# A three-layer interaction network (CIN) on one core: four tiles held in a PSUM bank, layer 2 per slab, and h spread by SBUF to SBUF transfers

## The chip, the cores and the metric

The kernel runs on one core of a Trainium2 chip. The metric is the time of one execution on the device in microseconds. Five engines take part: TensorE (PE) multiplies matrices into PSUM, VectorE (DVE) does the elementwise products, ScalarE (ACT) rounds, copies and applies the relu, GpSimd (POOL) subtracts, SyncE (SP) issues the transfers (DMA). Each runs its own program in order and waits for the others on semaphores.

## The reference

For 2048 samples x of 32 fields by 32 columns:

```python
def _cin(x, Ws, bs):
    h = x
    for i, (W, b) in enumerate(zip(Ws, bs)):
        O = W.shape[0]
        H = h.shape[1]
        z = jnp.einsum('bhd,bmd,ohm->bod', h, x, W.reshape(O, H, F))
        z = jax.nn.relu(z + b[None, :, None])
        if i < n_layers - 1:
            half = O // 2
            h, direct = (z[:, :half, :], z[:, half:, :])
        else:
            direct = z
        directs.append(direct)
    out = jnp.concatenate(directs, axis=1)
    return jnp.sum(out, axis=-1)
```

Layers 0 and 1 have 128 outputs each, of which 64 go on as h and 64 are summed over the columns; layer 2 has one output. All is float32. The output is 2048 x 129.

## The kernel before

**Tiling.** A chunk is 16 samples, 512 columns (sample and column d). There are 128 chunks; four of them are a slab, and all engines unroll a slab and loop over slabs (`chunks`). x is first copied to DRAM as rows by field, twice one below the other (`x_rows`, a slab at a time), so that a window of rows is x with its fields rotated.

**Layer 0** (`layer0`). A field pair product h*m is symmetric, so 16 rotations and a half do: DVE multiplies `xps` (x repeated four times, in PSUM) with four tiles of rotated x (`xlo`) into `prod0`, and TensorE takes four full-precision passes. The rotation by 16 is made for a whole slab at once: `prod16` = `xa` * `xb`, rounded (`prod16r`), the lower half of the partitions replaced by what rounding lost, and taken in two passes.

**Layer 1** (`layer1`). h (64 rows) lies twice in the 128 partitions of `ha`, and with its quarters exchanged in those of `hb`; each is multiplied with eight tiles of rotated x, four in `xlo` and four in `xhi`. The sixteen tiles come in five units (`UNITS`): DVE makes `prod1` (L590), ACT rounds it to `prodh` (L465), and POOL, or DVE for one unit of four tiles, subtracts to get what rounding lost, `prodl` (L213). TensorE takes three rounded passes a tile: high by high weights, low by high, high by low (`unit`, L378).

**h.** ACT writes `ha` in two pieces of 64 rows (L476) and `hb` in four pieces of 32 rows (L481), straight from the bank z0, and the summed half to `direct` (L486).

**Layer 2.** ACT writes layer 1's h to `h2` (L503), TensorE multiplies by W2 (`layer2_u`), DVE multiplies with `xq` (L603), TensorE sums over the fields (`layer2_sum`), ACT keeps `zlast` (L511); all this chunk by chunk.

**Order.** Each engine's order is written out by hand in its `step`: DVE makes layer 0 of chunk c + 1, then the five products of chunk c, its subtraction, then layer 2 and the sum of chunk c - 2. SyncE (`load`) waits until `xps` has been taken over, then issues xhi of two chunks back in its count, xlo, x and xq. The pairs and the next slab's copy come once a slab. PSUM has eight banks: z0, two for z1, two for ha, hb, xps and uz.

## Time and profile before

| | |
|---|---|
| time, median of 3 runs | 2247.89 us (2240.66 to 2249.98) |
| time of the profiled execution | 2247.25 us |
| its span | 2245.4 us |
| granted TensorE clock, mean | 0.984 |
| DMA | 346.82 MB, mean 154 GB/s |
| DMA queue of SP | 69.0% of 16 engines |

The span runs from the first to the last instruction in the trace. Four engines are busy for 86% to 93% of it; the rows on them stand below. "busy" of a matmul is modelled and its records overlap, so the distance between starts says more than a record's own length.

### The profile page before, as it was taken

How to read it: one execution, taken by the hardware profiler on the slowest of the kernel's cores; microseconds unless marked ns; L12 is line 12 of the kernel's file. 1: busy time of each engine (PE TensorE's matmuls, PEld its weight loads, DVE VectorE, ACT ScalarE, POOL GpSimd, SP SyncE). 2: the span in 40 equal slices, each digit the busy share in tenths (PEclk: the TensorE clock that was granted, in tenths of full speed). 3: DMA queues.
4: the chain of work that ended last, by engine and by line, in shares of the span. 5: the costliest groups of instructions: out<-in, count | busy, mean ns of one | idle time of the engine just before them, and what ended most of it. 6: DMA issues, size and time to landing. Idle time of an engine off the chain costs nothing.

```text
span 2245.4 us, 29995 instructions
## 1 busy us (share of the span) xinstructions
PE 2073.1 (92%) x8240; PEld 1454.1 (65%) x8240; DVE 2098.1 (93%) x1239; ACT 1920.1 (86%) x2602; POOL 2005.8 (89%) x780
## 2 busy tenths in 40 slices
PE   4899999999999999999999999999999999999997
PEld 2566666666666666666666766666666666666666
DVE  5889999999999999999999999999999999999996
ACT  3888898888998888998888988888989889988895
POOL 1889999889999899998999999999989899988997
PEclk8999999999999999999999999999999999999998
DMA  7677677667766776776776776776776677677661
GB/s 166 136 160 159 155 164 158 153 149 158 166 156 153 161 158 147 169 157 150 165 160 156 168 156 150 164 162 155 164 157 154 153 157 168 154 157 162 145 151 41
DMA packets 323502, 346.82 MB, mean 154 GB/s; under 512 B 150688, under 2 KB 167072, under 8 KB 323360
## 3 DMA queue, kind: packets, MB, share of 16 engines
q1 hardware_dynamic: 322608, 345.07, 69.0%
q10 hardware_dynamic: 880, 1.59, 0.2%
q8 instruction: 6, 0.10, 0.0%
q14 instruction: 8, 0.07, 0.0%
HBM read 345.52 MB, written 17.83 MB: 162 GB/s over the span
## 4 chain that ended last, share of the span: by engine, by line
SPq 31%; DMA 22%; ACT 15%; issue 14%; PE 11%; POOL 6%; DVE 1%; ACTq 0%; DVEq 0%; POOLq 0%
DMA x<-x_rows 17%; SPq L224 11%; ACT prodh L465 8%; SPq L268 8%; PE z L378 7%; SPq L250 6%; POOL prodl L213 6%; SPq L239 4%; DMA xhi<-x_rows 4%; PE z L367 3%; ACT ha L476 2%; ACT xps L437 2%; DMA x_rows<-in_r_x_dram 1%; ACT hb L481 1%; ACT direct L486 1%
## 5 line engine op out<-in xcount | busy, mean ns | idle before, releaser
L213 POOL TENSOR_TENSOR prodl<-prod,prodh 128x1024 fp32r<-128x1024 f32 x768 | 2004.6, 2647 | 222.0 <-ACT prodh L465 221.9
L465 ACT CAST prodh<-prod 128x1024 fp32r<-128x1024 f32 x1024 | 1022.3, 1047 | 116.7 <-DVE prod L590 72.3
L378 PE MATMUL z<-prodh,w1Th 128*128 128x512 f32 x2048 | 836.6, 409 | 17.0 <-POOL prodl L213 16.9
L378 PE MATMUL z<-prodl,w1Th 128*128 128x512 f32 x2048 | 805.7, 393 | 0.0
L378 PE MATMUL z<-prodh,w1Tl 128*128 128x512 f32 x2048 | 805.6, 393 | 0.0
L367 PE MATMUL z<-prod,w0T 128*128 128x512 f32 x1024 | 471.4, 604 | 46.9 <-ACT direct L486 45.5
L378 PEld LDWEIGHTS z<-prodh,w1Th 128*128 128x128 f32 x2048 | 388.0, 189 | 132.0 <-POOL prodl L213 31.6
L378 PEld LDWEIGHTS z<-prodh,w1Tl 128*128 128x128 f32 x2048 | 388.1, 189 | 86.1
L378 PEld LDWEIGHTS z<-prodl,w1Th 128*128 128x128 f32 x2048 | 389.1, 190 | 71.8
L213 DVE TENSOR_TENSOR prodl<-prod,prodh 128x2048 fp32r<-128x2048 f32 x128 | 417.8, 3264 | 3.1 <-ACT prodh L465 3.1
L590 DVE TENSOR_TENSOR prod<-ha,xhi 128x2048 f32<-128x2048 f32 x128 | 292.0, 2281 | 84.3 <-issue 83.5
L367 PEld LDWEIGHTS z<-prod,w0T 128*128 128x128 f32 x1024 | 196.2, 194 | 255.4 <-issue 227.6
L481 ACT ACTIVATE hb<-z,biases_and_qsel 32x512 f32<-32x512 f32 x512 | 329.8, 644 | 8.1
L590 DVE TENSOR_TENSOR prod<-hb,xhi 128x1024 f32<-128x1024 f32 x256 | 300.2, 1212 | 3.0 <-POOL prodl L213 3.0
L579 DVE TENSOR_TENSOR prod<-xps,xlo 128x2048 f32<-128x2048 f32 x128 | 291.6, 2278 | 11.8 <-ACT xps L437 11.8
L590 DVE TENSOR_TENSOR prod<-ha,xlo 128x2048 f32<-128x2048 f32 x128 | 291.6, 2278 | 0.9 <-ACT ha L476 0.9
L590 DVE TENSOR_TENSOR prod<-hb,xlo 128x2048 f32<-128x2048 f32 x128 | 291.6, 2278 | 0.0
L437 ACT COPY xps<-x 128x512 f32<-128x512 f32 x128 | 75.7, 591 | 140.9 <-DMA x<-x_rows 139.3
L476 ACT ACTIVATE ha<-z,biases_and_qsel 64x512 f32<-64x512 f32 x256 | 165.7, 647 | 1.7
L503 ACT ACTIVATE h<-z,biases_and_qsel 64x256 f32<-64x256 f32 x256 | 120.0, 469 | 13.4 <-PE z L378 8.6
L407 PE MATMUL uz<-biases_and_qsel,v 128*128 128x4 f32 x256 | 42.3, 236 | 79.9 <-DVE v L603 79.9
L407 PEld LDWEIGHTS uz<-biases_and_qsel,v 128*128 128x128 f32 x256 | 44.0, 190 | 109.7 <-DVE v L603 104.2
(53 smaller groups left out, 831.2 us busy)
## 6 DMA issues: line engine op xcount, KB each, us to landing
xlo<-x_rows SPq DMA_DIRECT2D x512, 256.0 KB
xhi<-x_rows SPq DMA_DIRECT2D x512, 256.0 KB, 4.7
x<-x_rows SPq DMA_DIRECT2D x128, 256.0 KB
x_rows<-in_r_x_dram SPq DMA_DIRECT2D x62, 256.0 KB, 10.4
xa<-x_rows SPq DMA_DIRECT2D x64, 128.0 KB
xb<-x_rows SPq DMA_DIRECT2D x64, 128.0 KB
xq<-x_rows SPq DMA_DIRECT2D x256, 32.0 KB
...
```

The lines of the kernel that those rows point to most:

```text
L213: return eng.tensor_tensor(prodl[:, part, :], prod1[:, part, :], prodh[:, part, :].bitcast(F32), ALU.subtract)
L224: sp.dma_start(slab_rows(i)[F * half:F * half + F], slab_in[i]).then_inc(s_slab, 16)
L250: sp.dma_start(xhi[Q * q:Q * q + Q, k, :, :], windows(xrows[4 * T0 + q:4 * T0 + q + F, bass.ds(c * C, C)])).then_inc(s_xhi[k], 16)
L268: sp.dma_start(xq[2 * Q * j:2 * Q * j + 2 * Q, k, :], cols[j]).then_inc(s_xq[k], 16)
L367: nc.tensor.matmul(z0[:, :], w0T[:, t, :], prod0[:, t, :], start=(t == 0), stop=False)
L378: mm = nc.tensor.matmul(z, w, p, start=first and t == FIRST[n] and m == 0, stop=last and t == FIRST[n + 1] - 1 and m == len(passes) - 1)
L437: nc.scalar.copy(xps[:, :], x4[:, :]).then_inc(s_xps, 1)
L465: nc.scalar.copy(prodh[:, part, :], prod1[:, part, :]).then_inc(s_hi[n], 1)
L476: last = nc.scalar.activation(h1[0][k % 2][H * half:H * half + H, :], z0[0:H, :], RELU, bias=b0s[0:H, :])
L481: last = nc.scalar.activation(h1[1][k % 2][Q * q:Q * q + Q, :], z0[s:s + Q, :], RELU, bias=b0s[s:s + Q, :])
L579: nc.vector.tensor_tensor(prod0[:, :, :], xps[:, :].unsqueeze(1).broadcast_to([P, T0, C]), xlo[:, k, :, :], ALU.mult).then_inc(s_p0, 1)
L590: nc.vector.tensor_tensor(prod1[:, tiles(n), :], h1[ab][k % 2][:, :].unsqueeze(1).broadcast_to([P, count, C]), rotated_x(k, t0, count), AL ...
```

## The change

Layer 1's sixteen tiles come in other units: P and R of four tiles (xhi, with ha and hb), Q and S of two (xlo), and A, B, C, D of one tile each (xlo). A to D are not written to SBUF: DVE multiplies into the one PSUM bank `dp` (`mult_dp`), ACT rounds from there (`cast_dp`), DVE subtracts from there (`low_dp`), and the next of the four may then use the bank. POOL subtracts P, Q, R, S, and also makes the pair product and its rounding loss, which DVE did.

W0 and b0 are loaded with their halves exchanged, so z0's rows 64 to 127 are h. ACT writes all 128 rows of z0 to `direct` in one piece (`out0`), copies h from there twice to `ha` (`copy_ha`); three transfers from SBUF to SBUF (`spread_hb`) put its quarters exchanged into `hbs`, and ACT copies `hbs` to the bank `hb` in one piece (`copy_hb`). `ha` has one bank where it had two.

Layer 2 is done once per slab: h2 holds four chunks, u takes two passes of 512 columns, DVE one product of 512 columns, the sum takes one pass with `qsel` as weights and gives 4 rows of 512; DVE sums over the columns (`reduce2`), and a small transfer by way of DRAM puts the results in place. SyncE's loads are in another order: x of chunk c + 3, the spread of chunk c + 1, xhi of c + 2, xlo of c + 4.

```diff
-    NU = len(UNITS)
-    FIRST = [sum(u[2] for u in UNITS[:n]) for n in range(NU + 1)]
-    MADE = [0, 2, 1, 3, 4]
-    TAKEN = [0, 2, 1, 3, 4]
+
+    assert F == Q and D == Q and O == P and NC == P
+
+    FIRST = {"P": 0, "R": 4, "Q": 8, "S": 10, "A": 12, "B": 13, "C": 14, "D": 15}
+    COUNT = {"P": 4, "R": 4, "Q": 2, "S": 2, "A": 1, "B": 1, "C": 1, "D": 1}
+    TILE0 = {"P": 4, "R": 4, "Q": 2, "S": 2, "A": 0, "B": 1, "C": 0, "D": 1}
+    SIDE = {"P": 0, "R": 1, "Q": 0, "S": 1, "A": 0, "B": 0, "C": 1, "D": 1}
+    LOWS = {"P": 2, "R": 2, "Q": 1, "S": 1, "A": 1, "B": 1, "C": 1, "D": 1}
...
         z0 = ps("z0", [P, C])
         z1 = [ps(f"z1_{i}", [P, C]) for i in range(2)]
-
-        h1 = [[ps("ha_0", [P, C]), ps("ha_1", [P, C])], [ps("hb", [P, C])] * 2]
+        h1 = [ps("ha", [P, C]), ps("hb", [P, C])]
         xps = ps("xps", [P, C])
         uz = ps("uz", [P, C])
...
+            def load_x4(c):
+                cols = xrows[0:F, bass.ds(c * C, C)]
+                sp.dma_start(x4[:, :], cols.unsqueeze(0).broadcast_to([4, F, C])).then_inc(s_x4, 16)
+
...
+            def spread_hb(c, k):
+                sp.wait_ge(s_r0, c + 1)
+                for dst, src, rows in ((0, Q, Q), (Q, 0, H), (3 * Q, 0, Q)):
+                    sp.dma_start(hbs[dst:dst + rows, :], direct[H + src:H + src + rows, k, :]).then_inc(s_hbs, 16)
+
...
+            def step(i, k):
+                c = BUFS * i + k
+                if k == 0 and (not known(i) or i + 1 < NS):
+                    sp.wait_ge(s_slab, 32 * i + 64)
+                    if not known(i) or i + 2 < NS:
+                        copy_slab(i + 2)
+                if not known(c) or c + 3 < NC:
+                    sp.wait_ge(s_xps, c + 3)
+                    load_x4(c + 3)
+                if not known(c) or c + 1 < NC:
+                    spread_hb(c + 1, (k + 1) % BUFS)
+                if not known(c) or c + 2 < NC:
+                    sp.wait_ge(s_p1["R"], c + 1)
+                    load_hi(c + 2, k)
+                if not known(c) or c + BUFS < NC:
+                    sp.wait_ge(s_dp, 4 * c + 4)
+                    load_lo(c + BUFS, k)
+                if k == 0 and (not known(i) or i + 1 < NS):
+                    sp.wait_ge(s_p16, i + 1)
+                    load_pairs(i + 1)
+                if k == 2:
+                    if not known(i) or i >= 1:
+                        sp.wait_ge(s_v, i)
+                    load_xq(i)
+                if k == 3 and (not known(i) or i >= 1):
+                    store_z2(i - 1)
 
...
+            def product16(g):
+                pool.wait_ge(s_x16, 64 * (g + 1))
+                nc.gpsimd.tensor_tensor(prod16[:, :], xa[:, :], xb[:, :], ALU.mult).then_inc(s_p16, 1)
+
+            def low16(g):
+                pool.wait_ge(s_h16, g + 1)
+                half = slice(P // 2, P)
+                nc.gpsimd.tensor_tensor(prod16r[half, :], prod16[half, :], prod16r[half, :].bitcast(F32),
+                                        ALU.subtract).then_inc(s_l16, 1)
+
...
                 c = BUFS * i + k
-                for n in MADE:
-                    if UNITS[n][3] == "pool":
-                        for j, part in enumerate(parts(n)):
-
-
-                            pool.wait_ge(s_hi[n], LOWS[n] * c + j + 1)
-                            low_half(nc.gpsimd, part).then_inc(s_lo[n], 1)
-
+                pairs = k == 2 and (not known(i) or i + 1 < NS)
+                if pairs:
+                    product16(i + 1)
+                low("P", 0, c)
+                low("Q", 0, c)
+                low("P", 1, c)
+                if pairs:
+                    pool.wait_ge(s_lo["P"], LOWS["P"] * c + 2)
+                    low16(i + 1)
...
+            def layer2_u(g):
+                pe.wait_ge(s_h2, BUFS * g + BUFS)
+                if not known(g) or g >= 1:
+                    pe.wait_ge(s_z2, g)
+                for j in range(2):
+                    mm = nc.tensor.matmul(uz[H * j:H * j + H, :], w2s[:, :], h2[:, j, :], start=True, stop=True)
+                mm.then_inc(s_u, 1)
+
+            def layer2_sum(g):
+                pe.wait_ge(s_v, g + 1)
+                nc.tensor.matmul(uz[0:BUFS, :], qsel[:, :], v[:, :], start=True, stop=True).then_inc(s_zT, 1)
+
+            def step(i, k):
+                c = BUFS * i + k
+                later = not known(i) or i >= 1
                 if not known(c) or c >= 2:
                     pe.wait_ge(s_z1r, c - 1)
-                for m, n in enumerate(TAKEN):
-                    pe.wait_ge(s_lo[n], LOWS[n] * (c + 1))
-                    unit(z1[k % 2][:, :], n, m == 0, m == NU - 1)
-                    if m == 0 and (not known(c) or c >= 2):
-                        layer2_sum(c - 2, (k - 2) % BUFS)
-                    if m == 1 and (not known(c) or c + 2 < NC):
-                        layer0(c + 2, (k + 2) % BUFS, i + (k + 2) // BUFS)
-                    if m == NU - 2 and (not known(c) or c >= 1):
-                        layer2_u(c - 1, (k - 1) % BUFS)
-
...
+            def cast(n, j, c):
+                if j == 0:
+                    act.wait_ge(s_p1[n], c + 1)
+                    if not known(c) or c >= 1:
+                        act.wait_ge(s_used[n], c)
+                nc.scalar.copy(prodh[:, part(n, j), :], prod1[:, part(n, j), :]).then_inc(s_hi[n], 1)
+
+            def cast_dp(n, c):
+                act.wait_ge(s_dp, 4 * c + "ABCD".index(n) + 1)
+                if not known(c) or c >= 1:
+                    act.wait_ge(s_used[n], c)
+                nc.scalar.copy(prodh[:, FIRST[n], :], dp[:, :]).then_inc(s_dh, 1)
+
+            def out0(c, k):
+                act.wait_ge(s_z0, c + 1)
+                if not known(c) or c >= BUFS:
+                    act.wait_ge(s_sum, c - BUFS + 1)
+                nc.scalar.activation(direct[:, k, :], z0[:, :], RELU, bias=b0s[:, :]).then_inc(s_r0, 1)
+
+            def copy_ha(c, k):
+                act.wait_ge(s_r0, c + 1)
+                if not known(c) or c >= 1:
+                    act.wait_ge(s_dp, 4 * c - 2)
+                for half in range(2):
+                    last = nc.scalar.copy(h1[0][H * half:H * half + H, :], direct[H:O, k, :])
+                last.then_inc(s_ha, 1)
+
+            def copy_hb(c):
+                act.wait_ge(s_hbs, 48 * c + 48)
+                if not known(c) or c >= 1:
+                    act.wait_ge(s_dp, 4 * c)
+                nc.scalar.copy(h1[1][:, :], hbs[:, :]).then_inc(s_hb, 1)
+
...
+            def out1(c, k, g):
+                act.wait_ge(s_used["D"], c + 1)
+                if not known(g) or g >= 1:
+                    act.wait_ge(s_u, g)
+                z = z1[k % 2]
+                row = H * (k % 2)
+                nc.scalar.activation(h2[row:row + H, k // 2, :], z[0:H, :], RELU, bias=b1s[0:H, :]).then_inc(s_h2, 1)
+                nc.scalar.activation(direct[H:O, k, :], z[H:O, :], RELU, bias=b1s[H:O, :]).then_inc(s_z1r, 1)
+
+            def out2(g):
+                act.wait_ge(s_zT, g + 1)
+                nc.scalar.activation(z2, uz[0:BUFS, :], RELU, bias=b2s[0:BUFS, :]).then_inc(s_z2, 1)
+
+            def step(i, k):
+                c = BUFS * i + k
+                cast_dp("A", c)
+                if k == 2 and (not known(i) or i >= 1):
+                    out2(i - 1)
+                cast("P", 0, c)
+                cast("Q", 0, c)
+                cast_dp("B", c)
+                if not known(c) or c + 2 < NC:
+                    copy_x(c + 2)
+                if not known(c) or c + 1 < NC:
+                    out0(c + 1, (k + 1) % BUFS)
+                cast("P", 1, c)
+                if k == 2 and (not known(i) or i + 1 < NS):
+                    round16(i + 1)
+                cast_dp("C", c)
+                cast("R", 0, c)
+                cast("S", 0, c)
+                cast_dp("D", c)
+                if not known(c) or c + 1 < NC:
+                    copy_ha(c + 1, (k + 1) % BUFS)
+                cast("R", 1, c)
+                if not known(c) or c + 1 < NC:
+                    copy_hb(c + 1)
+                if not known(c) or c >= 1:
+                    out1(c - 1, (k - 1) % BUFS, i + (k - 1) // BUFS)
+
+            for half in range(2):
...
+            def mult(n, c, k):
                 if not known(c) or c >= 1:
-                    dve.wait_ge(s_zT, c)
-                nc.vector.tensor_tensor(v[:, :], u, xq[:, k % 2, :], ALU.mult).then_inc(s_v, 1)
+                    dve.wait_ge(s_lo[n], LOWS[n] * c)
+                nc.vector.tensor_tensor(prod1[:, tiles(n), :],
+                                        h1[SIDE[n]][:, :].unsqueeze(1).broadcast_to([P, COUNT[n], C]),
+                                        x_of(n, k), ALU.mult).then_inc(s_p1[n], 1)
+
+            def mult_dp(n, c, k):
+                if n != "A":
+                    dve.wait_ge(s_lo["ABCD"["ABCD".index(n) - 1]], c + 1)
+                elif not known(c) or c >= 1:
+                    dve.wait_ge(s_lo["D"], c)
+                nc.vector.tensor_tensor(dp[:, :], h1[SIDE[n]][:, :], xlo[:, k, TILE0[n], :],
+                                        ALU.mult).then_inc(s_dp, 1)
+
+            def low_dp(n, c):
+                dve.wait_ge(s_dh, 4 * c + "ABCD".index(n) + 1)
+                nc.vector.tensor_tensor(prodl[:, FIRST[n], :], dp[:, :], prodh[:, FIRST[n], :].bitcast(F32),
+                                        ALU.subtract).then_inc(s_lo[n], 1)
+
...
+            def layer2(g):
+                dve.wait_ge(s_u, g + 1)
+                dve.wait_ge(s_xq, 16 * g + 16)
+                nc.vector.tensor_tensor(v[:, :], uz[:, :], xq[:, :], ALU.mult).then_inc(s_v, 1)
+
...
             def step(i, k):
                 c = BUFS * i + k
-                more = k == BUFS - 2 and (not known(c) or c + BUFS < NC)
+                later = not known(i) or i >= 1
                 if not known(c) or c + 1 < NC:
                     layer0(c + 1, (k + 1) % BUFS, i + (k + 1) // BUFS)
-                if more:
-                    product16(i + 1)
-                layer1(c, k, i)
-                if more:
-                    low16(i + 1)
+                dve.wait_ge(s_ha, c + 1)
+                mult_dp("A", c, k)
+                dve.wait_ge(s_xhi[k % 2], 64 * (BUFS // 2 * i + k // 2 + 1))
+                mult("P", c, k)
+                mult("Q", c, k)
+                low_dp("A", c)
+                mult_dp("B", c, k)
+                dve.wait_ge(s_hb, c + 1)
+                mult("R", c, k)
+                if k == 2 and later:
+                    reduce2(i - 1)
+                low_dp("B", c)
+                mult_dp("C", c, k)
+                mult("S", c, k)
+                low_dp("C", c)
+                mult_dp("D", c, k)
+                if k == 1 and later:
+                    layer2(i - 1)
                 if not known(c) or c >= 2:
-                    layer2(c - 2, (k - 2) % BUFS, i + (k - 2) // BUFS)
                     reduce(c - 2, (k - 2) % BUFS)
```

In the next two pieces, the first is the DVE's order of the kernel before in the chunk k = 2 of the first slab, with what each waits for. L590 are the products of layer 1, L213 and L633 the subtractions with two operands in SBUF, L627 the pair product.

```order
L579 TENSOR_TENSOR prod<-xps,xlo 128x2048 [waits x_in_psum,z0_done,x_ready3]
L627 TENSOR_TENSOR prod<-xa,xb 128x512 [waits x_pairs_ready]
L590 TENSOR_TENSOR prod<-ha,xlo 128x2048 [waits low_ready0,h_ready]
L590 TENSOR_TENSOR prod<-ha,xhi 128x2048 [waits low_ready2,x_upper_ready0,h_ready]
L590 TENSOR_TENSOR prod<-hb,xlo 128x2048 [waits low_ready1,h_ready]
L590 TENSOR_TENSOR prod<-hb,xhi 128x1024 [waits low_ready3,h_ready]
L590 TENSOR_TENSOR prod<-hb,xhi 128x1024 [waits low_ready4,h_ready]
L213 TENSOR_TENSOR prodl<-prod,prodh 128x2048 [waits high_ready2]
L633 TENSOR_TENSOR prod16r<-prod,prod16r 64x512 [waits prod16_high_ready]
L603 TENSOR_TENSOR v<-uz,xq 128x128 [waits xq_ready0,u_done]
L607 TENSOR_REDUCE sums<-direct 128x16 [waits z1_read]
```

The second is the changed kernel's DVE in the following chunk (k = 3).

```order
L610 TENSOR_TENSOR prod<-xps,xlo 128x2048 [waits x_in_psum,z0_done,x_lower_in0]
L625 TENSOR_TENSOR dp<-ha,xlo 128x512 [waits low_ready_D,ha_ready]
L616 TENSOR_TENSOR prod<-ha,xhi 128x2048 [waits low_ready_P,x_upper_in1]
L616 TENSOR_TENSOR prod<-ha,xlo 128x1024 [waits low_ready_Q]
L630 TENSOR_TENSOR prodl<-dp,prodh 128x512 [waits dp_high_ready]
L625 TENSOR_TENSOR dp<-ha,xlo 128x512 [waits low_ready_A]
L616 TENSOR_TENSOR prod<-hb,xhi 128x2048 [waits low_ready_R,hb_ready]
L630 TENSOR_TENSOR prodl<-dp,prodh 128x512 [waits dp_high_ready]
L625 TENSOR_TENSOR dp<-hb,xlo 128x512 [waits low_ready_B]
L616 TENSOR_TENSOR prod<-hb,xlo 128x1024 [waits low_ready_S]
L630 TENSOR_TENSOR prodl<-dp,prodh 128x512 [waits dp_high_ready]
L625 TENSOR_TENSOR dp<-hb,xlo 128x512 [waits low_ready_C]
```

The one subtraction of four tiles has become four of one tile out of dp, each waiting for ACT's rounding; each multiply into dp waits for the subtraction ahead of it. L627 and L633 are gone from this engine.

The next piece is SyncE in the kernel before, in the last slab, one chunk:

```order
L250 DMA xhi<-x_rows 32x4x512 [waits x_in_psum]
L250 DMA xhi<-x_rows 32x4x512 x3
L239 DMA xlo<-x_rows 32x4x512 x4
L244 DMA x<-x_rows 128x1x512
L268 DMA xq<-x_rows 64x1x128 x2
```

and SyncE in the changed kernel, one chunk of the last slab but one:

```order
L212 DMA x<-x_rows 128x1x512 [waits x_in_psum]
L228 DMA hbs<-direct 32x512 [waits layer0_out_ready]
L228 DMA hbs<-direct 64x512
L228 DMA hbs<-direct 32x512
L221 DMA xhi<-x_rows 32x4x512 [waits prod1_ready_R]
L221 DMA xhi<-x_rows 32x4x512 x3
L216 DMA xlo<-x_rows 32x4x512 [waits dp_ready]
L216 DMA xlo<-x_rows 32x4x512 x3
```

The load of x stood behind eight loads of xhi and xlo and now stands ahead of them; the three transfers of hbs come between, and a wait for ACT's out0 with them. xq is gone from three chunks of four.

## Rows read from the trace of the kernel before

**Rows 1.** page, part 1: busy time, share of the span, instructions of each engine

```profile
PE 2073.1 (92%) x8240; PEld 1454.1 (65%) x8240; DVE 2098.1 (93%) x1239; ACT 1920.1 (86%) x2602; POOL 2005.8 (89%) x780
```

**Rows 2.** timeline of DVE, five places: start us, us, engine, line, operation, tiles

```profile
41.87 2.29 DVE L579 TENSOR_TENSOR prod<-xps,xlo 128x2048 f32<-128x2048 f32 x1 [7.88 <-ACT xps L437]
...
1103.34 2.28 DVE L579 TENSOR_TENSOR prod<-xps,xlo 128x2048 f32<-128x2048 f32 x1
...
1107.69 2.28 DVE L590 TENSOR_TENSOR prod<-ha,xlo 128x2048 f32<-128x2048 f32 x1
1109.89 2.27 DVE L590 TENSOR_TENSOR prod<-ha,xhi 128x2048 f32<-128x2048 f32 x1
...
1170.73 2.28 DVE L579 TENSOR_TENSOR prod<-xps,xlo 128x2048 f32<-128x2048 f32 x1
...
2206.37 2.27 DVE L590 TENSOR_TENSOR prod<-ha,xlo 128x2048 f32<-128x2048 f32 x1
```

**Rows 3.** busy time in stretches: engines with counts, granted clock, DMA share, GB/s

```profile
1103.34:1170.73 67.39, 62.64 (x250) 43.50 (x250) 67.10 (x40) 59.69 (x82) 62.69 (x25) 1.00 0.71 159
1104.00:1108.00 4.00, 2.37 (x11) 1.68 (x10) 4.00 (x3) 3.89 (x7) 3.22 (x2) 1.00 1.01 238
30.00:40.00 10.00, 2.62 (x5) 0.70 (x3) 1.38 (x2) 0.62 (x1) 0.00 (x0) 0.69 0.99 191
```

**Rows 4.** groups on DVE and POOL: shapes, count, busy us, mean ns, idle before

```profile
L213 POOL TENSOR_TENSOR prodl<-prod,prodh 128x1024 fp32r<-128x1024 f32 x768 | 2004.6, 2647 | 222.0 <-ACT prodh L465 221.9
...
L213 DVE TENSOR_TENSOR prodl<-prod,prodh 128x2048 fp32r<-128x2048 f32 x128 | 417.8, 3264 | 3.1 <-ACT prodh L465 3.1
...
L590 DVE TENSOR_TENSOR prod<-hb,xhi 128x1024 f32<-128x1024 f32 x256 | 300.2, 1212 | 3.0 <-POOL prodl L213 3.0
L590 DVE TENSOR_TENSOR prod<-ha,xhi 128x2048 f32<-128x2048 f32 x128 | 292.0, 2281 | 84.3 <-issue 83.5 <-DMA xhi<-x_rows 0.6
...
L633 DVE TENSOR_TENSOR prod16r<-prod,prod16r 64x512 fp32r<-64x512 f32 x32 | 83.7, 2616 | 1.7 <-ACT prod16r L493 0.7
L607 DVE TENSOR_REDUCE sums<-direct 128x512 f32 x120 | 80.8, 673 | 0.0
...
L627 DVE TENSOR_TENSOR prod<-xa,xb 128x512 f32<-128x512 f32 x32 | 68.5, 2142 | 8.8 <-DMA xb<-x_rows 8.8
...
L644 DVE TENSOR_TENSOR w1Tl<-z,w1Th 128x512 fp32r<-128x512 f32 x4 | 2.7, 686 | 1.5 <-ACT w1Th L458 1.5
```

**Rows 5.** lines L213 and L633: count, then minimum, median, maximum ns

```profile
L213 POOL TENSOR_TENSOR prodl<-prod,prodh x768: 2346/2409/4502, 47.5 to 2226.4; 128x1024 fp32r<-128x1024 f32 x192
L213 DVE TENSOR_TENSOR prodl<-prod,prodh x128: 2278/3144/9131, 52.9 to 2215.2; 128x2048 fp32r<-128x2048 f32 x128
...
L633 DVE TENSOR_TENSOR prod16r<-prod,prod16r x32: 689/2742/2775, 33.3 to 2138.2; 64x512 fp32r<-64x512 f32 x32
```

**Rows 6.** timeline of PE, one layer-0 block and what follows it

```profile
1126.58 3.59 PE L367 MATMUL z<-prod,w0T 128*128 128x512 f32 x8
...
1130.47 0.39 PE L378 MATMUL z<-prodh,w1Th 128*128 128x512 f32 x1
1130.70 0.39 PE L378 MATMUL z<-prodl,w1Th 128*128 128x512 f32 x1
```

**Rows 7.** groups on ACT

```profile
L465 ACT CAST prodh<-prod 128x1024 fp32r<-128x1024 f32 x1024 | 1022.3, 1047 | 116.7 <-DVE prod L590 72.3 <-PE z L378 37.5
...
L486 ACT ACTIVATE direct<-z,biases_and_qsel 64x512 f32<-64x512 f32 x128 | 87.8, 686 | 3.2
...
L437 ACT COPY xps<-x 128x512 f32<-128x512 f32 x128 | 75.7, 591 | 140.9 <-DMA x<-x_rows 139.3
...
L458 ACT CAST w1Th<-z 128x512 fp32r<-128x512 f32 x4 | 2.2, 585 | 3.5 <-PE z L356 3.5
```

**Rows 8.** chain that ended last, in order of time: start us, us, what

```profile
1094.13 7.56 SPq L224
...
1106.79 9.86 DMA x<-x_rows
```

More of the change, by code:

```diff
@@ L175, in windows, with x_of @@
             return bass.AP(cols.tensor, cols.offset, [[row, F], [4 * row, T0], run])
-        def rotated_x(k, t0, count):
-            return xlo[:, k, t0:t0 + count, :] if t0 < T0 else xhi[:, k % 2, t0 - T0:t0 - T0 + count, :]
-        outd = out.rearrange("(g p k) o -> p g k o", p=P, k=4)
+        def x_of(n, k):
+            if TILE0[n] >= T0:
+                return xhi[:, k % 2, TILE0[n] - T0:TILE0[n] - T0 + COUNT[n], :]
+            return xlo[:, k, TILE0[n]:TILE0[n] + COUNT[n], :]
         block = ctx.enter_context(nc.Block())
@@ L193, in chunks @@
             for k in range(BUFS):
-                step(NC // BUFS - 1, k)
+                step(NS - 1, k)
         def known(c):
@@ L270, in slab, with load_xq @@
-            def slab(i, last=False):
-                sp.wait_ge(s_slab, 32 * i + 32)
-                if not last:
-                    copy_slab(i + 1)
-                for k in range(BUFS):
-                    load(i * BUFS + k, k)
-                    if k == PAIRS_AT and not last:
-                        load_pairs_of(i + 1)
+            def load_xq(g):
+                cols = xrows[0:F, bass.ds(g * BUFS * C, BUFS * C)].rearrange("f (k n) -> k f n", n=C)
+                sp.dma_start(xq[:, :], cols).then_inc(s_xq, 16)
@@ L279, in _ @@
             copy_samples(0, CB, s_first)
             sp.wait_ge(s_first, 32)
-            load(0, 0)
+            load_x4(0)
+            load_lo(0, 0)
             copy_samples(CB, BUFS * CB, s_slab)
+            load_hi(0, 0)
             sp.wait_ge(s_slab, 32)
             load_pairs(0)
-            for k in range(1, BUFS):
-                load(k, k)
+            sp.wait_ge(s_xps, 1)
+            load_x4(1)
+            load_lo(1, 1)
+            load_hi(1, 1)
             copy_slab(1)
-            load_pairs_of(1)
@@ L289, in _ @@
[L289 to L301 removed]
+            load_lo(2, 2)
@@ new lines, in _ @@
+            sp.wait_ge(s_xps, 2)
+            load_x4(2)
+            load_lo(3, 3)
+            spread_hb(0, 0)
+            for k in range(BUFS):
+                step(0, k)
+            with sp.Fori(1, NS - 2) as i:
+                for k in range(BUFS):
+                    step(i, k)
+            for i in (NS - 2, NS - 1):
+                for k in range(BUFS):
+                    step(i, k)
+            last = BUFS * (NS - 1)
+            sp.wait_ge(s_z2d, 16 * (NS - 1))
+            sp.dma_start(z2c[0:last, :], z2rows[0:last, :]).then_inc(s_z2c, 16)
@@ L396, in layer2_u @@
[L396 to L407 removed]
+                unit("Q", c, k, first=True)
@@ new lines, in step @@
+                unit("C", c, k)
+                unit("B", c, k)
+                if k == 1 and later:
+                    layer2_sum(i - 1)
+                unit("A", c, k)
+                unit("P", c, k)
+                if not known(c) or c + 2 < NC:
+                    layer0(c + 2, (k + 2) % BUFS, i + (k + 2) // BUFS)
+                unit("R", c, k)
+                unit("S", c, k)
+                if k == 0 and later:
+                    layer2_u(i - 1)
+                unit("D", c, k, last=True)
```

344 lines of the change are left out of this document (124 added, 220 removed).

## The prediction, made before the changed kernel was run

> **What bounds the kernel now.** I read the busy shares first [rows 1]. TensorE (PE) 92%, VectorE (DVE) 93% and GpSimd (POOL) 89% are all near full, ScalarE (ACT) is at 86%. No engine can be called the bound by its share alone, and a gain on one is worth something only until the next one is full. So I price one chunk on every engine, before and after.
>
> The chunk's length comes from the DVE timeline [rows 2]. Chunk 0's step starts at 41.87, chunk 127's first multiply at 2206.37: (2206.37 - 41.87) / 127 = 17.04 us a chunk, with a head of 41.9 and a tail of 2245.4 - 2206.4 = 39.0. One slab of four chunks, 1103.34 to 1170.73, takes 67.39, and in it DVE is busy for 67.10 us, TensorE for 62.64, POOL for 62.69 [rows 3]. DVE is the engine that never rests there, so the question is why it needs 16.8 us a chunk.
>
> The groups answer it [rows 4]. All products read one operand from PSUM and one from SBUF: 2.28 us for four tiles, 1.21 for two, whatever POOL does. The operations of DVE with two SBUF inputs are another matter. The subtraction of four tiles (L213) has a mean of 3.26 us and a minimum of 2.28; the half-size L633 has a median of 2.74 and a minimum of 0.69, taken before POOL had work [rows 5]. They wait for POOL, and POOL waits for them: its subtraction has a minimum of 2.35, a median of 2.41 and a mean of 2.65. DVE loses 3.26 - 2.28 = 0.98 us a chunk in L213, and per slab 2.62 - 0.69 = 1.93 in L633 and about 1.45 in L627 (mean 2.14, same size as L633 but 128 rows), together 1.8 us a chunk.
>
> **DVE after.** Every operation that remains there reads at most one operand from SBUF: the four single tiles A to D are multiplied into the bank dp and subtracted from there, and the two pair operations move to POOL. Per chunk: layer 0, P and R at 2.28 = 6.84; Q and S at 1.21 = 2.42; four multiplies into dp and four subtractions out of it at 0.686 (the L644 row is just such a subtraction with one PSUM input) = 5.49; the reduction 0.67; layer 2's product and reduction once in four chunks, (0.69 + 0.67) / 4 = 0.34. Sum 15.75. Multiplies that wait for nothing start 2.20 us apart although one lasts 2.28 [rows 2], so about nine of these operations give back 0.08 each, and the sum is 15.05. Writing a result to PSUM by DVE is in no row. ACT writes PSUM in 0.591 (L437) and reads it in 0.585 (L458) [rows 7], which differs by nothing; I take 0.686 and as bounds 0.60 and 0.80, that is -0.3 and +0.5 us a chunk.
>
> A rule of the Trainium skill speaks against so many small operations. The rows first: two independent multiplies overlap by 0.08 us [rows 2]. "VectorE: DVE Perf Modes", section "The DRAIN you can't avoid", says that after every DVE operation the pipe has to run empty before the next starts, so that the count of operations is to be kept low. By that rule the sum would stay at 15.75, which is the first rival below; by the rows it is 15.05.
>
> **TensorE after.** The block of layer 0 with its two pair passes takes 1130.47 - 1126.58 = 3.89 us, and rounded passes start 0.23 apart [rows 6]. The 48 passes of a chunk are 48 x 0.23 = 11.04. One full-precision pass of 512 columns is (3.89 - 2 x 0.23) / 4 = 0.86. Layer 2 is now three of these per slab, two for u and one for the sum, instead of eight narrow ones with u and four with a weight load of v: 3 x 0.86 / 4 = 0.65. Sum 11.04 + 3.89 + 0.65 = 15.58 us a chunk, 62.3 a slab. That is more than DVE's 15.05: TensorE becomes the bound.
>
> **POOL after.** Six subtractions of two tiles at 2.35 to 2.41 [rows 5] = 14.1 to 14.5, if nothing blocks them any more, and two pair operations of half that length, 1.2 each, once in four chunks = 0.6. Sum 14.7 to 15.1. If POOL kept its mean of 2.65 it would be 16.5, and the bound.
>
> **ACT after.** From [rows 7]: six casts of two tiles at 1.047 = 6.28, four casts out of dp at 0.585 = 2.34, layer 0's output in one piece of 128 rows 0.69, two copies to ha and one to hb at 0.591 = 1.77, the copy of x 0.59, two outputs of layer 1 at 0.69 = 1.37, and 0.3 for what happens once per slab. Sum 13.4, against 1920.1 / 128 = 15.0 before. ACT is not the bound.
>
> **DMA after.** 346.82 MB / 128 = 2.71 MB a chunk, plus 0.26 MB for the spread = 2.97. Full, the queue moves 238 GB/s [rows 3], so 12.5 us of 15.6. It fits. What counts is the latency. SyncE issues the spread of chunk c + 1 when ACT has written out0(c + 1); ACT takes hb from it after P1, C, R0, S0, D, two copies to ha and R1, that is 4 x 1.05 + 2 x 0.59 + 2 x 0.59 = 6.5 us of work and some 0.7 of waiting. The load of x for chunk c + 3 is all that is issued right ahead of it. In the kernel before, x landed 9.86 us after its issue, behind eight loads of xhi and xlo; and issuing the slab's copy held SyncE for 7.56 us [rows 8]. After the change the x load no longer stands behind them, and I expect the spread to land within 3 to 5 us, in the first two chunks of a slab within 6 to 8, behind the slab's copy and the pair loads. Were this cover gone, ACT's chunk would be 13.4 - 6.5 + the latency: over TensorE's 15.6 only from 8.7 us on. The same reordering takes away ACT's waits for x (139.3 us in all [rows 7]) and DVE's stalls ahead of xhi (83.5 us [rows 4]), since both are now loaded two chunks or more ahead.
>
> **Do the pieces fit in time?** Laid out from the start of DVE's layer 0 with the durations above: A 2.2, P 2.8, Q 5.0, subtraction A 6.15, B 6.95, R 7.6, subtraction B 9.8, C 10.6, S 11.2, subtraction C 12.4, D 13.15, reduction 13.8, subtraction D 14.4. ACT's cast of D ends at 14.55, 0.15 late; the others are in time. POOL: P0 6.2, Q0 8.55, P1 10.9, R0 13.3, then it waits for R1's cast until 16.9, S0 ends at 21.7. TensorE can take Q at 11.0 and C at 13.1, so it runs without a gap if it starts Q at 11.7 or later; its results hold up ACT's next casts only if it starts after about 14. TensorE thus has a buffer of some 2 us. Layer 2's u puts 1.7 us on it in one chunk of four. The buffer takes up most of this. I add 0.12 us a chunk for what leaks: 15.7.
>
> **Head and tail.** hb(0) is now spread after pairs, two x, lo(1) to lo(3), hi(0), hi(1) and a slab's copy: some 6.8 MB from about 15 us on. At the 191 GB/s that the stretch 30 to 40 shows [rows 3] this is 36 us; the slab's copy, which held SyncE for 7.56 us with small packets, and the waits between issues add some 15; hb(0) lands near 66. Chunk 0's R, at 7.6 in its step, then starts near 69: a virtual start of the step at 61, where it was 41.9 before. The first 10 us run with TensorE at half its clock, after such a wait (0.69 granted at 30 to 40); +3. Head 64. Tail: the step without layer 0 ends on TensorE after some 22 us, then output of layer 1, u, product, sum, reduction, a small DMA and the output's DMA, about 14.5, as many as before: 36.5.
>
> **Sum.** 64 + 127 x 15.7 + 36.5 = 2094 us for the span, and 2247.25 - 2245.4 = 1.9 around it: 2096. The profiled execution took 2247.25, the median is 2247.89; I forecast 2097.
>
> **Rivals.**
> 1. DVE is the bound: no overlap at all (15.75), and the single bank dp exposes 0.3 to 0.5 us of casts, since the subtraction of D waits for ACT and B, C and D wait for the subtraction just ahead of them. For it: DVE's order has three such waits on itself. Against: 2.20 us from start to start. 16.2 a chunk: 64 + 2057 + 36.5 + 2 = 2160. The skill's DRAIN rule, named above, leads here.
> 2. Subtractions out of dp still wait for POOL. If two of four pay half of L633's 1.93 us, DVE's chunk is 15.05 + 1.9 = 17.0: 2261, no change. Against: no row of a product with a PSUM operand is lengthened.
> 3. Slower: the spread lands late in every chunk. From 10.1 us on, ACT's 6.9 + latency is over the 17.04 of before; at 11 us a chunk is 17.9: 64 + 2273 + 36.5 + 2 = 2376. For it: x once landed after 9.86. Against: that stood behind 2 MB, the spread stands behind 0.25.
> 4. A short head (hb(0) near 50) and nothing leaked (15.58): 48 + 1979 + 36.5 + 2 = 2065.
>
> **Chances.** Forecast 0.62, with its own range 2070 to 2135 (15.5 to 16.0 a chunk); rival 1 0.22; rival 2 0.04; rival 3 0.05; rival 4 0.07. The range 2058 to 2172 takes in rival 4, the forecast and the greater part of rival 1, and leaves out about 0.16. Under 0.5% a measurement of this kernel can't tell from no change. Faster 0.91, same 0.04, slower 0.05.
>
> **What would show it.** DVE's subtractions out of dp at 0.69 us and POOL's at 2.4 with a narrow spread: the contention is gone. TensorE's passes 0.23 apart with few gaps in a slab of 62 to 63 us: it is the bound. ACT's copy to hb waiting for DMA: the latency counts. The first cast of chunk 0 near 67 us: the head. The forecast is wrong if a multiply into PSUM takes over 0.8 us, if POOL stays at 2.65, or if ACT's in-order waits chain the engines so that none is busy over 95%.

## The result, and the profile after

The changed kernel takes 2515.32 us (median of 4 runs, 2508.92 to 2518.66) against 2248.2 us: ratio 1.119, 95% interval 1.116 to 1.123. It is 12% slower. Forecast were 2097 us and a range of 2058 to 2172.

The page of the kernel after, busy shares and transfers (the last number of an issue row is the median time from issue to landing in us):

```profile
PE 2139.1 (85%) x7656; PEld 1481.2 (59%) x7656; DVE 1933.9 (77%) x1879; ACT 1619.5 (65%) x2250; POOL 1895.6 (76%) x844
...
DMA packets 333390, 380.41 MB, mean 152 GB/s; under 512 B 156864, under 2 KB 156864, under 8 KB 333120
...
xlo<-x_rows SPq DMA_DIRECT2D x512, 256.0 KB, 8.6
...
hbs<-direct SPq DMA_DIRECT2D x256, 64.0 KB, 4.1
...
x_rows<-in_r_x_dram SPq DMA_DIRECT2D x62, 256.0 KB, 14.4
```

Every engine is less busy than in [rows 1]: TensorE 85%, DVE 77%, ACT 65%, POOL 76%. None of them is the bound. The longest waits of the same kernel (us in total, times, longest):

```profile
ACT hb L494 <- DMA hbs<-direct: 714.2, 126, 22.5
POOL prodl L331 <- ACT prodh L468: 546.7, 120, 27.9
DVE prodl L630 <- ACT prodh L474: 502.6, 142, 17.0
PE z L406 <- POOL prodl L331: 323.4, 75, 20.6
...
ACT xps L461 <- DMA x<-x_rows: 4.1, 2, 3.3
```

ACT waits 714.2 us for the spread of hb, 5.6 us a chunk. The three waits below follow from it: while ACT stands at its copy to hb (L494), the cast of A that DVE needs and the cast of P that POOL needs stand behind it. The wait for x, which [rows 7] showed with 139.3 us, is gone as forecast. One such place, in ACT's timeline and in SyncE's (start us, us):

```profile
1236.45 1.05 ACT L468 CAST prodh<-prod 128x1024 fp32r<-128x1024 f32 x1
1247.14 0.59 ACT L494 COPY hb<-hbs 128x512 f32<-128x512 f32 x1 [9.64 <-DMA hbs<-direct]
...
1249.08 0.59 ACT L474 CAST prodh<-dp 128x512 fp32r<-128x512 f32 x1
```

```profile
1204.12 11.63 SPq L204 DMA_DIRECT2D x_rows<-in_r_x_dram  x2
...
1230.19 0.54 SPq L212 DMA_DIRECT2D x<-x_rows  x1
1230.81 2.44 SPq L228 DMA_DIRECT2D hbs<-direct  x3
1233.44 2.99 SPq L221 DMA_DIRECT2D xhi<-x_rows  x4
1236.71 5.31 SPq L216 DMA_DIRECT2D xlo<-x_rows  x4
1253.23 0.62 SPq L212 DMA_DIRECT2D x<-x_rows  x1
```

The spread was issued from 1230.81 on, right after x. ACT could copy it only at 1247.14, 16.3 us after its first issue and some 14 us after its last. The next chunk's x followed 23.04 us after this one. Over the whole trace ACT waited in 126 chunks, and from the spread's first issue to ACT's copy passed 11.8 us in the mean (7.4 to 18.3); a chunk took 19.0 us. The page's median from issue to landing, 4.1 us for the pieces of 64 KB, is far shorter than what ACT saw, so what follows goes by ACT's copy where it can. What the DMA engines did in some stretches around it (busy time of PE, its weight loads, DVE, ACT and POOL with counts, then granted clock, DMA share, GB/s; the last row is a whole slab):

```profile
1226.00:1230.00 4.00, 4.00 (x17) 2.91 (x16) 2.77 (x3) 3.95 (x6) 1.87 (x2) 1.00 1.05 219
...
1246.00:1252.00 6.00, 3.68 (x16) 2.63 (x14) 2.27 (x3) 4.79 (x7) 0.62 (x1) 1.00 0.26 77
1252.00:1256.00 4.00, 0.00 (x0) 0.00 (x0) 3.97 (x5) 4.00 (x8) 4.00 (x2) 0.55 0.25 55
1129.48:1202.52 73.04, 64.81 (x239) 44.94 (x239) 59.77 (x60) 50.55 (x71) 58.19 (x27) 0.95 0.79 160
```

The share is 1.05 while all work, and 0.26 and 0.25 in the ten microseconds from 1246 on: as much as four of sixteen engines, moving 77 GB/s at the most. Of the 900 stretches of 2 us from 200 to 2000 us, 17% have a share of 0.24 to 0.30, and only 4% less: there is nearly always work for four engines. TensorE, starved, stands idle from 1252 to 1256, and its granted clock is 0.55 there, mostly the level of 1.2 GHz. This slab takes 73.04 us, with TensorE busy for 64.81; the mean slab takes 76.0.

### The profile page after: what moved, and what is told of

Same layout as the page of the kernel before. It is cut to its first block, busy times and chain, and to the rows that moved or that the text cites. A ratio compares the mean times of both kernels' runs of the same rounds, so it can differ in the third digit from the quotient of the medians.

```text
span 2507.1 us, 30069 instructions
## 1 busy us (share of the span) xinstructions
PE 2139.1 (85%) x7656; PEld 1481.2 (59%) x7656; DVE 1933.9 (77%) x1879; ACT 1619.5 (65%) x2250; POOL 1895.6 (76%) x844
## 4 chain that ended last, share of the span: by engine, by line
POOL 59%; issue 34%; PE 3%; DMA 2%; SPq 2%; ACT 1%; POOLq 0%; DVE 0%; DVEq 0%; ACTq 0%
POOL prodl L331 56%; PE z L406 2%; DMA hbs<-direct 2%; POOL prod16r L326 2%; POOL prod L321 2%; DMA x_rows<-in_r_x_dram 1%; PE z L394 1%; SPq L204 1%; SPq L216 0%; SPq L221 0%; ACT prodh L468 0%; POOLq L330 0%; SPq L228 0%; POOLq L52 0%; POOLq L182 0%
## 5 line engine op out<-in xcount | busy, mean ns | idle before, releaser
L331 POOL TENSOR_TENSOR prodl<-prod,prodh 128x1024 fp32r<-128x1024 f32 x768 | 1813.2, 2399 | 549.5 <-ACT prodh L468 546.7
L468 ACT CAST prodh<-prod 128x1024 fp32r<-128x1024 f32 x768 | 781.3, 1045 | 45.7 <-PE z L406 39.9
L630 DVE TENSOR_TENSOR prodl<-dp,prodh 128x512 fp32r<-128x512 f32 x512 | 350.6, 685 | 507.5 <-ACT prodh L474 502.6
L494 ACT COPY hb<-hbs 128x512 f32<-128x512 f32 x128 | 75.6, 591 | 714.3 <-DMA hbs<-direct 714.2
L474 ACT CAST prodh<-dp 128x512 fp32r<-128x512 f32 x512 | 299.0, 584 | 42.2 <-DVE dp L625 35.0
L616 DVE TENSOR_TENSOR prod<-hb,xhi 128x2048 f32<-128x2048 f32 x128 | 291.9, 2281 | 0.0
L625 DVE TENSOR_TENSOR dp<-hb,xlo 128x512 f32<-128x512 f32 x256 | 179.1, 700 | 8.8
L625 DVE TENSOR_TENSOR dp<-ha,xlo 128x512 f32<-128x512 f32 x256 | 177.9, 695 | 4.9 <-ACT ha L487 0.5
L616 DVE TENSOR_TENSOR prod<-ha,xlo 128x1024 f32<-128x1024 f32 x128 | 155.6, 1215 | 0.0
L616 DVE TENSOR_TENSOR prod<-hb,xlo 128x1024 f32<-128x1024 f32 x128 | 155.5, 1215 | 0.0
L487 ACT COPY ha<-direct 64x512 f32<-64x512 f32 x256 | 149.5, 584 | 4.7
```

The lines of the kernel that those rows point to most:

```text
L331: nc.gpsimd.tensor_tensor(prodl[:, part(n, j), :], prod1[:, part(n, j), :], prodh[:, part(n, j), :].bitcast(F32), ALU.subtract).then_inc(s ...
L468: nc.scalar.copy(prodh[:, part(n, j), :], prod1[:, part(n, j), :]).then_inc(s_hi[n], 1)
L474: nc.scalar.copy(prodh[:, FIRST[n], :], dp[:, :]).then_inc(s_dh, 1)
L487: last = nc.scalar.copy(h1[0][H * half:H * half + H, :], direct[H:O, k, :])
L494: nc.scalar.copy(h1[1][:, :], hbs[:, :]).then_inc(s_hb, 1)
L616: nc.vector.tensor_tensor(prod1[:, tiles(n), :], h1[SIDE[n]][:, :].unsqueeze(1).broadcast_to([P, COUNT[n], C]), x_of(n, k), ALU.mult).then ...
```

## The experiments

**x cut in four.**

```diff
-                sp.dma_start(x4[:, :], cols.unsqueeze(0).broadcast_to([4, F, C])).then_inc(s_x4, 16)
+                for q in range(4):
+                    sp.dma_start(x4[Q * q:Q * q + Q, :], cols).then_inc(s_x4, 16)
```

> Edit: the load of x for a chunk, one transfer whose source has 4 as its outermost dimension, is issued as four transfers of 32 partitions each, same bytes. Theory A (four DMA engines lag): in the changed kernel the DMA share stands at 0.25 to 0.27 for 8 us at a time, as if 4 of 16 engines worked alone, and the spread's shares on these engines stand behind x, pairs and xq. If x is the greater part of that, ACT's wait for hbs falls from 714 us to under 350 and the time from 2515 to 2250 or less. Theory B (the issuing queue: the spread is issued too late, behind the slab's copy and out0): the wait for hbs stays over 600 us and the time within 2480 to 2560. Theory C (too many bytes): the same as B, since the bytes are the same.

Measured: 2079.07 us, ratio to before 0.925 (0.921 to 0.929). The page, the waits and the DMA issues of this kernel:

```profile
PE 2022.3 (97%) x7656; PEld 1411.4 (68%) x7656; DVE 1929.8 (93%) x1879; ACT 1651.1 (80%) x2250; POOL 1900.2 (92%) x844
...
DMA packets 341071, 380.45 MB, mean 183 GB/s; under 512 B 164544, under 2 KB 164544, under 8 KB 340800
```

```profile
DVE prodl L631 <- ACT prodh L475: 76.6, 130, 13.1
ACT hb L495 <- DMA hbs<-direct: 63.5, 32, 16.6
```

```profile
x<-x_rows SPq DMA_DIRECT2D x512, 64.0 KB, 2.1
hbs<-direct SPq DMA_DIRECT2D x256, 64.0 KB, 2.0
hbs<-direct SPq DMA_DIRECT2D x128, 128.0 KB, 2.3
```

The bytes are the same 380 MB, yet at 183 GB/s where it was 152. The spread's transfers of 64 KB land 2.0 us after their issue instead of 4.1, ACT's wait falls from 714.2 to 63.5, and TensorE is busy for 97%. B, which expected a wait of over 600 us, and C fall: this one line is the difference between 12% slower and 7.5% faster.

**The spread on a queue of its own.** In `out0`, ACT waits for its own write and issues the three transfers; SyncE no longer does.

```diff
+                act.wait_ge(s_r0, c + 1)
+                for dst, src, rows in ((0, Q, Q), (Q, 0, H), (3 * Q, 0, Q)):
+                    act.dma_start(hbs[dst:dst + rows, :], direct[H + src:H + src + rows, k, :]).then_inc(s_hbs, 16)
```

> Edit: the three transfers of the spread are issued by ACT right behind out0, on its own queue, instead of by SyncE. Theory A (four engines lag, in the order of one ring): a queue of its own lets the spread pass the x, xlo and xhi that stand in SyncE's queue; ACT's wait for hbs falls under 200 us, time 2150 to 2300, ACT pays some 1.5 us a chunk for issuing. Theory B (late issue): the same fall, so that this run alone does not tell A from B; what it tells is whether queueing at all is the cause. Theory C (bytes): the spread still lands late, time over 2400.

Measured: 2397.55 us, ratio 1.067 (1.062 to 1.072): over what A expected, just under what C did. Waits of this kernel:

```profile
ACT xps L453 <- DMA x<-x_rows: 266.4, 70, 9.5
...
POOL prod L313 <- DMA xb<-x_rows: 235.0, 32, 37.9
...
ACT hb L489 <- DMA hbs<-direct: 142.9, 96, 4.0
```

The wait for the spread falls from 714.2 to 142.9 us, under the 200 that A expected: the queue is part of the matter. But with the spread let past, the lag shows at x and at the pairs. The bytes move at 159 GB/s, little faster than 152 and far from the 183 with x cut. ACT also stands behind its own issues for 239.8 us in all, 1.9 a chunk where A expected 1.5, and no run tells how much of the time lost is that. The expectation of A was wrong in that it took the order in the queue for the whole matter.

**No spread.** ACT copies hb from `direct` in four pieces.

```diff
-                nc.scalar.copy(h1[1][:, :], hbs[:, :]).then_inc(s_hb, 1)
+                for q in range(4):
+                    s = H + Q * ((q + 1) % 2)
+                    last = nc.scalar.copy(h1[1][Q * q:Q * q + Q, :], direct[s:s + Q, k, :])
+                last.then_inc(s_hb, 1)
```

> Edit: no spread; ACT copies hb from direct in four pieces of 32 rows (4 x 0.59 us in place of 1 x 0.59), everything else stays. All theories that blame the spread: its 714 us of waiting go, ACT has 13.4 + 1.8 = 15.2 us a chunk, TensorE stays the bound at 15.6 to 16.0: 2070 to 2140. A rival that the rest of the change (single bank dp, single bank ha, the order) also loses: over 2250.

Measured: 2280.22 us, ratio 1.015 (1.008 to 1.022), with these waits:

```profile
ACT xps L453 <- DMA x<-x_rows: 258.6, 69, 9.7
POOL prod L313 <- DMA xb<-x_rows: 246.2, 32, 36.7
```

The spread is where the lag hurts most, but not its cause: without it x and the pairs are late. Its absence gives 235 us and still not the 2070 to 2140 expected. The time lies where the rival expected it that blames the rest of the change (over 2250); the last kernel below, which also has no spread and all transfers cut, takes 2067, so the rest is not at fault.

**The slab's copy later.** It is issued behind the first chunk's xlo instead of ahead of x.

```diff
-                    if not known(i) or i + 2 < NS:
-                        copy_slab(i + 2)
...
+                if k == 0 and (not known(i) or i + 2 < NS):
+                    copy_slab(i + 2)
```

> Edit: the slab's copy, which holds SyncE for 11.6 us, is issued after the spread, xhi and xlo of the slab's first chunk instead of ahead of them. Theory B (late issue): the first chunk's spread is issued some 10 us earlier and lands earlier, time falls by 31 x 5 to 10 us, to 2200 to 2370. Theory A (four engines lag): the wait moves to the next chunk, time within 2% of 2515.

Measured: 2485.91 us, ratio 1.106; the wait for hbs is 644.6 us. That is 1.2% less than 2515: the 11.6 us for which the slab's copy holds SyncE matter little, as A expected; B expected 2200 to 2370.

**x on two engines.**

```diff
+                for j in range(2):
+                    sp.dma_start(x4[H * j:H * j + H, :], cols.unsqueeze(0).broadcast_to([2, F, C])).then_inc(s_x4, 16)
```

> Edit: the load of x as two transfers of 64 partitions, whose source has 2 as its outermost dimension; same bytes. Theory A in numbers: a transfer runs on as many DMA engines as its outermost dimension gives, and always on the same low ones. Per slab the fullest engine of the changed kernel then has 256 packets of 2 KB from xlo and xhi, 128 from x, 64 from the pairs, 32 from xq and 32 from the spread, 512 in all; at 0.143 us each (the mean of such a packet in the trace before) that is 73 us a slab, and the changed kernel takes about 75. Here x has 256 on each of two engines, 640 in all, 92 us a slab: 2800 to 3050 us. A theory without this rule (x is late because it is one large transfer; two smaller ones help): below 2515.

Measured: 2848.19 us, ratio 1.266 (1.260 to 1.272), wait for hbs:

```profile
ACT hb L495 <- DMA hbs<-direct: 1114.8, 126, 24.4
```

Two smaller transfers instead of one make it 13% slower still, inside the 2800 to 3050 expected. If the two had gone to different engines, four would have shared the load as before; so both run on the same two. The trace shows it, in a stretch where TensorE is idle:

```profile
1120.00:1126.00 6.00, 0.00 (x0) 0.00 (x0) 4.26 (x5) 5.93 (x9) 3.21 (x2) 0.57 0.14 37
```

The DMA share stands at 0.14, as much as two of sixteen engines, where it stood at 0.26 with x on four. 16% of the 900 stretches of 2 us have a share of 0.12 to 0.16 here, against 1% in the changed kernel.

**Pairs and xq cut, x not.** In the same way as x; then x too, as a last step:

```diff
+                    for half in range(2):
+                        for q in range(4):
+                            p0 = P // 2 * half + G * q
+                            sp.dma_start(dst[p0:p0 + G, :],
+                                         xrows[row:row + G, bass.ds(g * BUFS * C + q * C, C)]).then_inc(s_x16, 16)
...
+                for q in range(4):
+                    sp.dma_start(xq[Q * q:Q * q + Q, :], xrows[0:F, bass.ds(g * BUFS * C + q * C, C)]).then_inc(s_xq, 16)
```

> Edit: x stays one transfer, but the pairs (16 transfers of 16 partitions for 4 of 64) and xq (4 of 32 partitions for 1 of 128) are cut so that every transfer has an outermost dimension of 16 or 32. Theory A: the fullest engine has 256 + 128 + 16 + 8 + 32 = 440 packets a slab, 63 us, nearly TensorE's 62: 2080 to 2220. A theory in which x alone is at fault, since it stands right ahead of the spread: over 2400.

> Edit: x, the pairs and xq all cut as in the two other kernels. Theory A: the fullest engine has 256 + 32 + 16 + 8 + 32 = 344 packets, 49 us a slab, far under TensorE's 62.3. TensorE was busy for 97% of the span with x alone cut (2079 us), so at most 1.5% is left: 2045 to 2080. If SyncE's 15 more issues per slab cost something: up to 2110.

Measured: 2290.16 us without x cut (ratio 1.018; 514.7 us of waiting for hbs), above the 2080 to 2220 expected; 2075.93 us with it (0.922, 0.921 to 0.924), inside the range.

The packets of 2 KB on the fullest engine per slab, by theory A, and the times:

| kernel | packets | us |
|---|---|---|
| x on two engines | 640 | 2848 |
| changed kernel | 512 | 2515 |
| no spread | 480 | 2280 |
| pairs and xq cut | 440 | 2290 |
| x cut | 416 | 2079 |
| all cut | 344 | 2076 |

The last two have TensorE as their bound. The count gives the direction, but neither the order nor the price. Cutting the pairs and xq takes 72 packets off and gives 225 us; cutting x takes 96 off and gives 436, although TensorE stops the gain there. Between 440 packets and 416 lie 211 us. So x, which comes in every chunk, does more harm as one transfer than its packets say.

Nor has a packet one price. The 0.143 us of the expectation is the mean in the kernel before (this mean and those that follow leave out the first and last 200 us of each trace). In the kernels with x cut and with all cut the mean is 0.142 and 0.143 us, but in every variant of the changed kernel that has x as one transfer it lies between 0.153 and 0.167. In the kernel with pairs and xq cut it is 0.161; with it 440 packets come to 70.8 us, and a slab took 69.3. For the changed kernel it gives 512 x 0.158 = 81 where the mean slab took 76.0: too much, since packets are shorter while few engines work (77 GB/s on four engines is 0.106 us a packet). That 512 x 0.143 met the slab shown above was chance. Why packets last longer beside an x in one transfer stays open.

**The spread ahead of x**, once with pairs and xq cut and once in the changed kernel as it is (`spread_hb` moved above the wait for xps and `load_x4`).

> Edit: e10_pq (only pairs and xq cut, x one transfer on four engines) with the spread issued ahead of the chunk's x instead of behind it. e10_pq took 2290, more than its 440 packets on the fullest engine ask for (63 us a slab, 2080 to 2150). If the rest was latency, the x of the same chunk on four engines right ahead of the spread: 2090 to 2170. If it is the load of these engines over the slab: 2250 to 2300.

> Edit: the changed kernel as it is, with the spread issued ahead of the chunk's x. If the 512 packets of the fullest engine (73 us a slab) bind it, the order changes little: 2400 to 2520. If x right ahead of the spread is the whole cause: under 2250.

Measured: 2332.3 us (against 2290.16) and 2451.73 us (against 2515.32). The second lies where A expected it, and not under 2250, as it would if x right ahead of the spread were the whole cause. The first missed both expectations and is slower than with x ahead: the place of x in the queue isn't what made that kernel slower than 440 packets of 0.143 us ask for. ACT now waits 455.7 us for hbs and 109.8 for x.

**The kernel before with even transfers**: x and the pairs cut, nothing else.

> Edit in the kernel before: x and the pairs cut in the same way. Theory A: the kernel before had 256 + 128 + 64 = 448 packets of 2 KB and 256 of 512 bytes on its fullest engines, 64 + 7 = 71 us, against 67.4 us a slab: it was bound by them too, DVE beside it. With 304 packets DVE and POOL remain with their contention, and the waits for x and xhi (139 us on ACT, 84 us on DVE) go: 2130 to 2200. If the kernel before was bound by DVE alone, as its busy shares say: 2230 to 2250.

Measured: 2204.58 us, ratio 0.979 (0.977 to 0.981), 5 us over the expected range. Its DVE is busy for 2124.9 us, 96% of the span. So x and the pairs on four engines cost the kernel before only 2%; DVE stood right behind.

**The pair operations back on DVE**, with all transfers cut.

> Edit: e2_all with the pair product and its rounding loss back on DVE (two SBUF inputs each) instead of POOL. If the contention seen before is what DVE lost there, each of the two lasts over 2 us beside POOL instead of 0.69, DVE gets some 4.8 us more a slab (60.4 + 4.8 = 65, over TensorE's 62.3), POOL 2.5 us less: 2130 to 2170. If contention is not the reason, the two last 0.69 each and the time is 2075 to 2090.

Measured: 2109.53 us, ratio 0.939 (0.935 to 0.942), against 0.922: slower, by less than expected. The two groups on DVE:

```profile
L616 DVE TENSOR_TENSOR prod<-xa,xb 128x512 f32<-128x512 f32 x32 | 71.8, 2243 | 4.6 <-DMA xb<-x_rows 4.6
L621 DVE TENSOR_TENSOR prod16r<-prod,prod16r 64x512 fp32r<-64x512 f32 x32 | 36.3, 1133 | 1.7 <-ACT prod16r L481 0.7
```

Each of the two takes 0.69 us at its shortest. Beside POOL the pair product lasts 2.24 us in the mean; the half-size subtraction 1.13, not the 2.62 of [rows 4]. The contention is there, but not of a fixed size; what sets the size no run shows.

**No spread, all transfers cut.**

> Edit: x, pairs and xq cut as in e2_all, and no spread: ACT copies hb from direct in four pieces of 32 rows. With even engines the spread costs no waiting (e2_all's ACT doesn't wait for hbs), so this measures what the spread is worth: ACT goes from 13.4 to 15.2 us a chunk, still under TensorE's 15.6. If only TensorE counts: 2065 to 2090, the same as e2_all. If ACT's in-order waits matter once it is nearly full: 2100 to 2180.

Measured: 2066.89 us (2066.71 to 2067.72), ratio 0.919 (0.916 to 0.923), the lowest ratio of all. Its interval and that of all cut with the spread (0.922) overlap, so the two count as equal. Where TensorE is the bound, the spread brings nothing: ACT has room for the four pieces. One stretch of it:

```profile
1200.00:1262.00 62.00, 62.00 (x237) 43.29 (x236) 59.16 (x58) 57.35 (x82) 58.93 (x27) 1.00 0.80 172
```

TensorE is busy in all of its 62 us.

## Why the prediction was wrong

**The bound and its price were right, once the transfers are even.** With x cut, two starts of DVE's layer 0 a slab apart:

```profile
1100.87 2.28 DVE L611 TENSOR_TENSOR prod<-xps,xlo 128x2048 f32<-128x2048 f32 x1
...
1163.53 2.28 DVE L611 TENSOR_TENSOR prod<-xps,xlo 128x2048 f32<-128x2048 f32 x1
```

62.66 us, or 15.67 a chunk, where the sum said 15.7 with TensorE as the bound; 2079 against 2097. Most of those 18 us are the head, below.

**The durations were right.** Groups of the kernel after, to set beside [rows 4, 5]:

```profile
L331 POOL TENSOR_TENSOR prodl<-prod,prodh 128x1024 fp32r<-128x1024 f32 x768 | 1813.2, 2399 | 549.5 <-ACT prodh L468 546.7
...
L630 DVE TENSOR_TENSOR prodl<-dp,prodh 128x512 fp32r<-128x512 f32 x512 | 350.6, 685 | 507.5 <-ACT prodh L474 502.6
...
L625 DVE TENSOR_TENSOR dp<-hb,xlo 128x512 f32<-128x512 f32 x256 | 179.1, 700 | 8.8
...
L326 POOL TENSOR_TENSOR prod16r<-prod,prod16r 64x512 fp32r<-64x512 f32 x32 | 41.1, 1285 | 3.3 <-ACT prod16r L500 0.9
```

The subtraction out of dp takes 0.685 us (0.686 taken), the multiply into dp 0.700, POOL's subtraction 2.40 instead of 2.65, the rounding loss of the pairs on POOL 1.29 (1.2 taken). Rival 2, contention that stays, is out. So is rival 1, which asked for 16.2 us a chunk: with x cut DVE's many small operations fit into 15.67, and multiplies that wait for nothing start 2.20 us apart as before.

**The tail was right, the head only beside the uneven load.** In the changed kernel ACT copied hb(0) at 70.2, where 66 was forecast, and the tail, from chunk 127's first multiply at 2472.2, took 34.9 where 36.5 was. But the 66 were reckoned without the lag. With x cut ACT copied hb(0) at 57.8, and chunk 127's first multiply stood at 2041.4: less 127 x 15.67 that is a head of 51, where the sum had 64.

**The step that failed is "DMA after".** "Full, the queue moves 238 GB/s, so 12.5 us of 15.6. It fits", and "I expect the spread to land within 3 to 5 us". From its first issue to ACT's copy it took 11.8 us in the mean of the 126 chunks where ACT waited. The prediction's own rule, 6.9 us of ACT plus the latency, makes 18.7 us a chunk of that; 19.0 were measured, where the sum had 15.7.

What the fit overlooked: the 238 GB/s are a peak with all sixteen engines at work. By the theory above four of them had 512 packets a slab where the other twelve had 288 (xlo, xhi and the spread), and for those four the slab was too short. That x as one transfer on four engines is what made the kernel slow is shown, by cutting it and by putting it on two. That it acts through the load of these engines over a slab is argued: the count alone doesn't give the times.

Even with x cut the 3 to 5 us were too few: in the 32 chunks where ACT waited, it took 7.2 to 10.6 us from first issue to copy. In the other chunks ACT's work covered it, and 63.5 us of waiting in all did no harm.

**The trace before had the sign in sight.** x landed 9.86 us after its issue [rows 8], and I put that down to the eight loads ahead of it alone. In the slab of [rows 3] there are stretches such as this:

```profile
1128.00:1130.00 2.00, 2.00 (x7) 0.82 (x5) 2.00 (x2) 1.58 (x3) 2.00 (x1) 1.00 0.26 95
```

A share of 0.24 to 0.30 stands in 16% of the stretches of 2 us from 200 to 2000 us.

**Rival 3 was the right one.** It had the place, the effect and nearly the price: the spread lands late, ACT's in-order wait holds all, and at 11 us the time is 2376. It was given 0.05. The reason against it was order (x, not the spread, stood behind 2 MB), and order is the smaller part: issuing the spread first gave 64 us of the 267 lost, a queue of its own 118; cutting x gave 436. What made the latency, rival 3 didn't know any more than the forecast did.

The Trainium skill states the rule that the runs point to, in "DMA: Bandwidth & Descriptors", section "Why a DMA increments its semaphore by 16 and not by 1": a transfer uses the largest number of engines up to 16 that divides the outermost dimension of both sides, and one whose descriptors the hardware makes takes the lowest-numbered ones. The trace agrees with four for x (a share of 0.26) and, in the kernel with x as two transfers, with the same two for both (a share of 0.14). Which engine a packet ran on the profile doesn't say, so that they are the lowest-numbered no run here shows.

**What the change is worth by itself**: on even transfers 2075.93 against 2204.58, 5.8% faster. Of these 129 us the pair operations' move to POOL is 34 (2109.53 to 2075.93); the rest, between dp, layer 2 per slab and the new order of work, no run splits. The spread has no part in it: without it the time is 2066.89.
